# Routed rows that carry the normalised row beside the raw one, made by GpSimd

**Profile.** One profiled execution on the slowest core, in us unless ns is written; L12 is line 12 of the kernel. 1 busy time (PEld: TensorE's weight loads), 2 busy tenths in 40 slices (PEclk: granted clock), 3 DMA queues, 4 the chain that ended last, 5 costly groups with the idle time before them and its releaser, 6 DMA issues.

```text
span 303.7 us, 9824 instructions
## 1 busy us (share of the span) xinstructions
PE 281.8 (93%) x3181; PEld 222.3 (73%) x3182; DVE 210.6 (69%) x611; ACT 104.2 (34%) x258; POOL 130.5 (43%) x157
## 2 busy tenths in 40 slices
PE   7999999999999999999999999789758999999970
PEld 6567767777677677677776876678647999999960
DVE  6677668868777786796696787864845666666650
ACT  1121230220311312303203113354425777777730
POOL 9602124153362452543533617208562454455551
PEclk9999999999999999999999999889796999999996
DMA  7855436375566575575665444332242444434210
GB/s 248 261 156 156 126 81 196 105 203 162 157 228 173 151 219 166 174 217 130 210 211 157 131 125 120 83 77 90 91 145 71 124 132 126 110 117 126 89 55 0
DMA packets 30955, 43.25 MB, mean 142 GB/s; under 512 B 7629, under 2 KB 17998, under 8 KB 30928
## 3 DMA queue, kind: packets, MB, share of 16 engines
q1 hardware_dynamic: 17744, 21.49, 25.8%
q10 hardware_dynamic: 9776, 12.85, 14.2%
q0 software_dynamic: 3408, 8.59, 8.0%
HBM read 24.83 MB, written 10.60 MB: 117 GB/s over the span
## 4 chain that ended last, share of the span: by engine, by line
PE 77%; DVE 9%; issue 4%; POOL 2%; ACT 2%; another core or an unknown queue 1%; DMA 1%; POOLq 0%; DVEq 0%; ACTq 0%
PE ps_qo L413 16%; PE ps_pr L397 16%; PE ps_av L459 9%; PE ps_so L438 6%; PE ps_to L620 5%; PE ps_av L620 5%; PE ps_so L608 5%; PE ps_tr L608 5%; PE ps_pr L596 3%; PE ps_to L472 2%; PE ps_tr L447 2%; DMA sb_ct<-ctx_in 1%; DVE sb_st L875 1%; PE ps_pr L405 1%
## 5 line engine op out<-in xcount | busy, mean ns | idle before, releaser
L397 PE MATMUL ps_pr<-sb_wkv,sb_ct 128*128 128x512 f32 x120 | 58.2, 608 | 0.2 <-DVE sb_y_v L805 0.2
L668 ACT ACTIVATE sb_pe_x<-sb_pe_x 128x512 f32<-128x512 f32 x16 | 10.1, 631 | 112.4 <-DVE sb_pe_x L837 112.4
L1267 POOL TENSOR_SCALAR sb_ve<-sb_mv 128x2 f32<-128x2 f32 x16 | 3.5, 220 | 78.7 <-DVE sb_mv L795 76.2
L1282 POOL DMA_INDIRECT routed_rows<-sb_xs,sb_pos_i x32 | 32.6, 1019 | 8.3 <-issue 8.0
L397 PEld LDWEIGHTS ps_pr<-sb_wkv,sb_ct 128*128 128x128 f32 x120 | 20.5, 189 | 17.9 <-issue 17.6
L413 PE MATMUL ps_qo<-sb_wog,sb_ot 128*128 128x264 f32 x128 | 32.4, 397 | 1.3 <-ACT sb_ot L679 1.3
L413 PEld LDWEIGHTS ps_qo<-sb_wog,sb_ot 128*128 128x128 f32 x128 | 24.5, 193 | 11.5 <-issue 6.2
L459 PE MATMUL ps_av<-sb_vb,sb_at 128*32 128x128 f32 x1024 | 31.8, 274 | 0.5 <-issue 0.5
L459 PEld LDWEIGHTS ps_av<-sb_vb,sb_at 128*32 128x32 f32 x1024 | 27.1, 110 | 6.0 <-issue 5.9
L438 PE MATMUL ps_so<-sb_kb,sb_y_q 128*32 128x128 f32 x1024 | 31.2, 273 | 0.0
L292 POOL TENSOR_TENSOR sb_cn<-sb_om,sb_rt 128x512 f32<-128x512 f32 x15 | 19.3, 1290 | 24.4 <-DVE sb_om L861 24.4
(11 more groups left out here) (147 smaller groups left out, 491.9 us busy)
## 6 DMA issues: line engine op xcount, KB each, us to landing
sb_x<-x_in ACTq DMA_DIRECT2D x16, 256.0 KB, 4.0
sb_kb<-sb_y_k SPq DMA_DIRECT2D x124, 32.0 KB
sb_vb<-sb_y_v SPq DMA_DIRECT2D x124, 32.0 KB
sb_ct<-ctx_in ACTq DMA_DIRECT2D x14, 256.0 KB, 3.1
sb_xt<-xt_in_ ACTq DMA_DIRECT2D x14, 256.0 KB, 4.5
sb_xb<-routed_rows SPq DMA_DIRECT2D x25, 134.0 KB
sb_w_all<-w_in_ SPq DMA_DIRECT2D x4, 514.0 KB
sb_w<-w_in SPq DMA_DIRECT2D x4, 512.0 KB
```

The costliest lines, as they stand in the source:

```text
L397: last = pe.matmul(pr[:, s * 512:(s + 1) * 512], lhsT=ct[i][:, kc, s, :], rhs=wkv[:, :, kc, :], start=(kc == 0), stop=(kc == KC - 1))
L668: act.activation(pe_x[:], pe_x[:], ACT.Exp, scale=float(H) ** -0.5).then_inc(exp_done, 1)
L1282: pool.indirect_dma_start(rows, bass.IndirectOffsetOnAxis(ap=pos_i[:, 2 * (j % 2) + s:2 * (j % 2) + s + 1], axis=0), rows_of(j)[:, s, :], ...
```

**Starting point.**

- device time, median of 3: 306.88 us (305.84 to 307.1)
- profiled execution, its own time: 305.56 us
- its span: 303.7 us
- TensorE matmul busy: 281.8 us, 93% of the span
- VectorE busy: 210.6 us, 69%
- ScalarE busy: 104.2 us, 34%
- GpSimd busy: 130.5 us, 43%
- granted TensorE clock, mean: 0.969 of full speed
- DMA: 43.25 MB, mean 142 GB/s, up to 261 GB/s in one of 40 slices
- share of the chain that ended last: PE 77%, DVE 9%, issue 4%, POOL 2%, ACT 2%

**Reference program.**

```python
# x, context: 8 x 512 x 256
h = layernorm(x)
Q, K, V = h @ Wq.T, context @ Wk.T, context @ Wv.T        # split into 16 x 16 per token
qk = einsum('blih,bljh->blij', Q, K) / sqrt(16)           # per token: a 16 x 16 matrix over i, j
valued = einsum('blij,bljh->blih', softmax(qk), V)
x = x + tanh(g_xattn) * (valued.swapaxes(-2, -1).reshape(b, l, 256) @ Wo.T)
f = layernorm(x).reshape(-1, 256)
idx = argmax(softmax(f @ Wg + bg))                        # one expert per token
y = gelu(f @ W1[idx] + b1[idx]) @ W2[idx] + b2[idx]
x = x + tanh(g_ffn) * y
```

**Patch.** A row in `routed_rows` grows from 268 to 524 numbers: behind the raw row stand 256 more, the normalised row, which GpSimd computes in `norm_x1` before the row is written. `norm_b` is gone, and TensorE transposes the fetched normalised row itself. The ring of fetched rows and `yo` lie in `kb[0]` and `vb[0]`, which are free by then. The last two pairs are ordered anew on all engines: output projections come in halves (`project_o_13`, `_14`, `_15`), pair 14 has its own copy `ot_14` and goes to another PSUM bank, VectorE divides for pair 14 too, the routing of the last two batches is spread tile by tile between stores, and the second table is made later.

```diff
-MEAN, RSTD, TOK = D + E, D + E + 1, D + E + 2
-ROW = D + E + 4
+MEAN, RSTD, TOK, XN = D + E, D + E + 1, D + E + 2, D + E + 4
+ROW = D + E + 4 + D
...
-        spare = wkv[:].rearrange("p v k c -> p (v k c)")
-        xb = [sb(f"xb_{i}", [P, ROW])[:] for i in range(RING - 3)] + [spare[:, ROW * i:ROW * (i + 1)] for i in range(3)]
-        xbn = [ct[0][:, i].rearrange("p s t -> p (s t)") for i in range(2)]
+        spare = [(kb[0], W1 * W1_RING, 3), (vb[0], 4 * P, RING - 3)]
+        xb = [t[:].rearrange("p t f -> p (t f)")[:, first + ROW * i:first + ROW * (i + 1)]
+              for t, first, count in spare for i in range(count)]
         xbt = [ct[1][:, i] for i in range(2)]
         ht = [sb(f"ht_{i}", [P, KC, P]) for i in range(2)]
-        yo = [sb(f"yo_{i}", [P, D]) for i in range(2)]
+        yo = [vb[0][:].rearrange("p t f -> p (t f)")[:, T8 * 32 * H - D * (i + 1):T8 * 32 * H - D * i] for i in range(2)]
...
                 project_264(ot, wog, qo, wo_done)
 
+            def project_o_13(s):
+
+                if s == 0:
+                    pe.wait_ge(ot_out, last_pair - 1)
+                    pe.wait_ge(res_step, 3 * (last_pair - 3) + 1)
+                project_264(ot, wog, qo, wo_done, (s,))
...
                 transpose_o(n - 1)
                 transpose_a(n)
-                project_o(n - 1)
+                project_o_13(0)
                 pe.wait_ge(vb_in[0], SPREAD * (pairs // 2))
                 values(n, 0, None)
                 pe.wait_ge(kb_in[1], SPREAD * (pairs // 2))
                 scores(n + 1, 1)
                 transpose_o(n)
-                project_o(n)
+                project_o_13(1)
+                project_o_14(0)
                 transpose_a(n + 1)
+                project_o_14(1)
+                pe.wait_ge(vb_in[1], SPREAD * (pairs // 2))
+                values(n + 1, 1, None)
                 pe.wait_ge(late_in, LATE)
                 pe.wait_ge(tab_done, 1)
-                transpose_b(0, 0)
-                transpose_b(1, 1)
-                pe.wait_ge(vb_in[1], SPREAD * (pairs // 2))
-                values(n + 1, 1, None)
-                ranks(last_batch - 1)
+                transpose_b(0, 0, 0)
+                transpose_b(1, 1, 0)
                 layer1(0, 0, 0)
                 transpose_o(n + 1)
-                transpose_b(2, 0)
-                project_o(n + 1)
-
-
-            def transpose_b(b, i):
-                pe.wait_ge(xbn_done, b + 1)
+                layer1(1, 1, 0)
+                transpose_b(2, 2, 0)
+                project_o_15(0)
+                ranks(last_batch - 1)
+                project_o_15(1)
+                layer2(0, 0)
+                transpose_b(3, 3, 0)
+
+
+            def transpose_b(b, q, turn):
+                i = q % 2
+                pe.wait_ge(xb_in[q], 16 * (turn + 1))
                 wait(pe, xbt_out, b - 1)
                 if isinstance(b, int) and b == 0:
-                    pe.wait_ge(qn_done, pairs)
+                    pe.wait_ge(res_step, 3 * (last_pair - 1) + 1)
                 for kc in range(KC):
-                    last = pe.transpose(x_t_ps[i][:, kc * P:(kc + 1) * P], xbn[i][:, kc * P:(kc + 1) * P], ident)
+                    last = pe.transpose(x_t_ps[i][:, kc * P:(kc + 1) * P], xb[q][:, XN + kc * P:XN + (kc + 1) * P], ident)
                 last.then_inc(xbt_done, 1)
...
-            for b in range(1, EARLY):
+            for b in range(2, EARLY):
                 if b == 4:
                     layer1(4, 4, 0)
+                    layer2(3, 1)
                     pe.wait_ge(res_step, 3 * last_pair + 1)
                     ranks(last_batch)
-                    layer2(3, 1)
-                    transpose_b(6, 0)
+                    transpose_b(6, 6, 0)
                 else:
                     expert_slot(b, b % RING, b // RING)
-                if b == RING:
+                if b == RING + 4:
...
                 copy_ot(n - 1)
                 copy_at(n)
                 scale_q(n + 1, pr)
-                copy_ot(n)
+                spread_v(act, n + 1, 1, range(1, T8, 2))
+                copy_ot(n, ot_14)
                 exps(n + 1)
+                copy_at(n + 1)
                 act.activation(gelu_0[:], tg[:], ACT.Gelu)
-                copy_at(n + 1)
-                copy_xbt(0, 0)
                 act.wait_ge(tab_done, 1)
                 act.wait_ge(late_in, LATE)
                 copy_w1(0, 0)
+                copy_w1(1, 1)
+                copy_xbt(0, 0)
                 copy_xbt(1, 1)
-                copy_w1(1, 1)
                 gelu(0, 0)
                 copy_ot(n + 1)
                 copy_xbt(2, 0)
...
-            def norm_b(b, q, turn):
-                i = q % 2
-                dve.wait_ge(xb_in[q], 16 * (turn + 1))
-                wait(dve, xbt_done, b - 1)
-                dve.tensor_scalar(xbn[i][:], xb[q][:, 0:D], xb[q][:, MEAN:MEAN + 1], xb[q][:, RSTD:RSTD + 1],
-                                  ALU.subtract, ALU.mult).then_inc(xbn_done, 1)
...
                 turn_q(n + 1)
                 tab_6(0)
-                residual(n - 1, (n - 1) % 4)
                 tab_7(0)
+                turn_o(n)
+                divide(dve, n)
                 tab_8(0)
                 tab_9(0)
                 tab_10(0)
-                turn_o(n)
-                stats_1(n - 1, (n - 1) % 4)
-                stats_2(n - 1, (n - 1) % 4)
                 largest(n + 1)
                 shift(n + 1)
+                residual(n - 1, (n - 1) % 4)
+                stats_1(n - 1, (n - 1) % 4)
+                sums(n + 1)
+                stats_2(n - 1, (n - 1) % 4)
+                invert(n + 1)
+                residual(n, n % 4, pr)
+                turn_inverse(n + 1)
+                stats_1(n, n % 4)
+                turn_o(n + 1)
+                divide(dve, n + 1)
+                stats_2(n, n % 4)
+                pick_1(m, xs[m % 2])
+                pick_2(m)
                 taken_1()
-                norm_b(0, 0, 0)
+                pick_3(m)
                 taken_2()
-                norm_b(1, 1, 0)
+                pick_4(m)
                 taken_3()
-                sums(n + 1)
-                pick_1(m, xs[m % 2])
-                invert(n + 1)
-                pick_2(m)
-                turn_inverse(n + 1)
-                pick_3(m)
-                residual(n, n % 4)
-                pick_4(m)
                 pick_5(m)
                 pick_6(m)
                 pick_7(m)
-                turn_o(n + 1)
-                divide(dve, n + 1)
-                norm_b(2, 2, 0)
                 read_ranks(m)
                 place_1(m)
-                stats_1(n, n % 4)
+                residual(n + 1, (n + 1) % 4)
                 place_2(m)
-                stats_2(n, n % 4)
+                stats_1(n + 1, (n + 1) % 4)
                 place_3(m)
-                norm_b(3, 3, 0)
-                residual(n + 1, (n + 1) % 4)
-                stats_1(n + 1, (n + 1) % 4)
                 stats_2(n + 1, (n + 1) % 4)
 
             def wait_k(q, t):
...
             def expert_slot(b, q, turn):
                 known = isinstance(b, int)
-                if not known or b + 3 < blocks:
-                    norm_b(b + 3, (q + 3) % RING, turn + (q + 3) // RING)
                 if not known or b > 0:
                     finish(b - 1, (q - 1) % RING, RING // OUT * turn + (q - 1) // OUT)
...
             expert_slot(1, 1, 0)
             pick_1(m, xs[m % 2])
             pick_2(m)
+            expert_slot(2, 2, 0)
             pick_3(m)
             pick_4(m)
-            expert_slot(2, 2, 0)
             pick_5(m)
             pick_6(m)
             pick_7(m)
             expert_slot(3, 3, 0)
+            expert_slot(4, 4, 0)
             read_ranks(m)
             place_1(m)
+            place_2(m)
+            place_3(m)
+            expert_slot(5, 5, 0)
             tab_1(1, m + 1)
-            place_2(m)
             tab_2(1)
-            place_3(m)
-            expert_slot(4, 4, 0)
+            expert_slot(6, 6, 0)
             tab_2b()
             tab_3(1)
             tab_4(1)
+            expert_slot(7, 7, 0)
             tab_5(1)
-            expert_slot(5, 5, 0)
             tab_6(1)
-            tab_7(1)
-            tab_8(1)
-            tab_9(1)
-            tab_10(1)
-            expert_slot(6, 6, 0)
-            lap_1()
-            lap_2()
-            lap_3()
-            for b in range(RING - 1, EARLY):
-                if b == RING + 2:
+            for b in range(RING, RING + 2):
+                expert_slot(b, b % RING, b // RING)
...
+            def norm_x1(n, j):
+                wait_apart(pool, res_pow, n + 1, passed_pool)
+                for s in range(2):
+                    last = pool.tensor_scalar(rows_of(j)[:, s, XN:XN + D], rows_of(j)[:, s, 0:D], rows_of(j)[:, s, MEAN:MEAN + 1],
+                                              rows_of(j)[:, s, RSTD:RSTD + 1], ALU.subtract, ALU.mult)
+                last.then_inc(xn_done, 1)
+
```

(139 more changed lines are left out.)

**After the run.** New time over old: 1.010, so slower.

The changed kernel takes 308.04 us (median of 26 runs, 305.42 to 310.19) against 305.24 us (26 runs, 302.74 to 308.1) for the kernel before: ratio 1.010, 95% interval 1.0071 to 1.0129. It is slower by about 3 us.

A forecast was written before the change was run, and what follows sets the result against it. TensorE was taken to set the pace in the experts, with the gain only in the hand-over: 306.9 - 4.5 = 302.4 us, less a little if the clock stays up, so 302.0 us, range 297.5 to 306.

The forecast's parts named there:

- a faster kernel: Whole kernel: chance 0.74 of being faster, 0.15 of staying within half a per cent, 0.11 of being slower.
- GpSimd's normalisation: Attention loop: two added 128x256 operations a pair, estimated 1.3 us a pair in a slot of over 10 us, off the path.
- The sum: Whole kernel: 306.9 - 4.5 = 302.4 us, less a little if the clock stays up, giving 302.0 us.
- settled block loop: Expert loop: TensorE repeats every 1.98 us without a gap, so freeing VectorE of a normalisation is worth nothing.
- The first loss in the hand-over: Attention to experts: 4.6 us lost, beginning with TensorE waiting 1.57 us for VectorE's normalised row; about 4.5 us comes back.
- The second stop: Hand-over, at 228.01 us: ScalarE's 3.09 us wait, taken for instruction fetching over DMA rings, stays; double-width rows may lengthen it.
- Slower by wider rows: Hand-over: wider rows delay first fetches and instruction loading by some 6 us, ending at 308.5 us; slower overall had chance 0.11.

**Why the prediction was wrong.**

Forecast were 302.0 us and a faster kernel; measured were 308.04 us against 305.24 us, slower by 1.0% (0.71 to 1.29%). The main cause: in the hand-over from attention to the experts, GpSimd issues stores and row writes as indirect DMAs back to back, and while such a run lasts, results of TensorE reach ScalarE and VectorE late. The change put GpSimd's normalisation of the last pairs in front of these DMAs, so that nine followed one another (216.74 to 228.16 us) where seven had (217.90 to 226.64), and the step from the second layer of block 5 to that of block 6 grew from 6.67 to 9.52 us. That used up what the change had gained just before. With VectorE normalising the last three pairs instead, the kernel took 303.54 us, the level of the one before (ratio 0.9995, 0.9966 to 1.0023). With the first eight stores taken from GpSimd, and their rows left out of the output, it took 295.89 us, and with eight DMAs that no engine needs in their places 309.11 us. The sum also began too high, at the 306.9 us of three runs where 26 gave 305.24; that made the miss smaller.

Point by point:

- Nothing to gain in the settled block loop: right. A block takes 1.98 us before and after. The attention loop, where GpSimd's new work was said to stay off the path, did not move either: 165.72 and 165.82 us from the first to the fifteenth pair's scores.
- The first loss in the hand-over, TensorE waiting 1.57 us for a normalisation by VectorE, comes back: right in its mechanism, too large in its sum. That wait is gone, and the transposes of blocks 4 to 8 take 9.44 us (211.56 to 221.00) instead of 12.91, 3.5 us less where 4.5 were forecast. Its worth in time is not shown. With the first eight stores moved in both kernels, 295.89 us stood against 298.57, but on two chips and with four row writes still in a row in the latter; between the transposes of blocks 4 and 8 the two differed by 1.7 us (9.67 and 11.34).
- The second stop, where ScalarE had stood 3.09 us on something "remote", was taken for the fetching of instructions, which nothing in the change would remove. This step failed, and it turned the sign. No instructions were fetched in either stop: their queues moved nothing from 224 to 239 us in the kernel before, nor from 219 to 233 us in the changed one. The stop is the held-up hand-on of TensorE's results. In the kernel before it ended 1.4 us after GpSimd's run of seven DMAs (226.64 to 228.01), and it came back in full when eight DMAs that no engine needs were put where stores had been taken out (step of 2.99 us without them, 10.12 with them). A faster TensorE reached block 6 earlier only to wait longer: 6.31 us instead of 3.54. The clock fell with it, to 0.83 on average from 210 to 240 us, as before the change; with the stores moved it stayed at 1.00.
- GpSimd's normalisation was put at 1.3 us a pair, off the path. It takes 1247 ns for each of two tiles, 2.5 us a pair. Over the attention loop that is indeed free. At its end it is not, and this step failed too, since the same queue must then write the rows and store the blocks: in the kernel before, four such operations before the first store made the step 10.64 us instead of 6.67, while the time of that run (310.04 us against 304.38) left the ratio open. The Trainium skill (GPSIMD Engine Reference, Elementwise — side-by-side cycle accounting) puts GpSimd at about 2.6 cycles an element for an operation on two tensors, VectorE at about 1. The normalisation reads one tensor and two values a row; even by the figure for two tensors, 256 elements at the page's 1.2 GHz would be some 0.55 us, an estimate. The trace has 1247 ns on GpSimd and about 413 ns on VectorE, and the measurement decides.
- Slower by wider rows was named as the strongest way to the other side, at 308.5 us. The time was close, the reason wrong: with rows of the old width in the DMA, 43.24 MB instead of 53.60 MB, the kernel still took 307.41 us.

How the row of TensorE has to be read follows from the stop. In the changed kernel its timeline had the first layer of block 6 begun at 219.24 us and block 7's at 222.18, and the gelu that needed the former began at 228.88. The Trainium skill (Perfetto Trace Analysis, Tensor Engine Instruction (MATMUL, LD_WEIGHTS)) says that a matmul's end in the profile is estimated, and that its semaphore update goes out only once PSUM has acknowledged all its bytes. The trace agrees in so far as the end shown for a matmul was no sign that its consumer could go on. The other direction was prompt in the same stretch: ScalarE ended a copy at 222.12 us, for which it had itself stood 2.62 us waiting for TensorE, and TensorE began the first layer of block 7 with it at 222.18. Which path is blocked while GpSimd issues, the runs do not show; that stays open.

**What to carry to other kernels.**

Before work is moved to an engine that is "only 43% busy", look at what its queue holds at the one place where the end is set: here GpSimd had time in the loop and none in the hand-over. When a wait has "remote" or an unknown releaser, line it up with what every other engine does over the same stretch before naming a cause, and count unbroken runs of indirect DMAs on GpSimd: having the first eight stores issued elsewhere as plain DMAs took the kernel before from 304.38 to 298.57 us on one chip and the changed one from 308.04 to 295.89 on two, with eight blocks' rows left out of the output. Spacing them was not tried. A gain ahead of such a stop is lost in it until the stop itself is taken away.

**What the runs showed of the hardware.**

- Indirect DMAs issued back to back on GpSimd, about 1.0 us each with 0.3 us between, delay TensorE's hand-on to ScalarE and VectorE: after nine in a row the gelu had waited 5.87 us (changed kernel) and 7.32 us (before, with norms added), after seven 3.09 us (before). The count alone does not set the delay: in the changed kernel with its last norms on VectorE, five in a row went with a step between second layers of 5.97 us and six, a little later, with one of 3.84. DMA load does not do it: with the stores moved, the DMA share was 0.75 from 210 to 240 us (0.53 in the changed kernel), and TensorE waited 0.61 us for the gelu of that block.
- A subtraction and multiplication of 128x256 numbers by two per-row values took GpSimd 1247 ns and VectorE about 413 ns a tile.
- The start-up differs by over 2 us between executions, in both kernels: the first scores began at 15.15 us in the kernel before and at 17.26 us in it with norms added later on, at 17.37 us in the changed one and at 14.62 us in it with its last norms on VectorE.
